# A second set of keys made by VectorE instead of TensorE, projections in 64-column halves, and a new order of small jobs

### What does this kernel compute?

```python
qkv = data @ W_qkv + b_qkv                         # data is layer-normed x
q, k, v = (each reshaped to n, l, 16, 64)
scores = jnp.einsum('nqhd,nkhd->nhqk', q, k)
attention = softmax(scores / sqrt(64), axis=3)
out = jnp.einsum('nhql,nlhd->nqhd', attention, v).reshape(n, l, 1024)
return out @ W_out + b_out
```

### What was edited?

VectorE makes the plain keys. The four key blocks of a stage lie in one row of seven blocks, `keys`: the leading parts of blocks 1, 2, 3 of differences, then block 0 (plain), then three blocks that VectorE makes by adding the difference in `misc` to the plain block before it. The maxima read blocks 3 to 6; stage 0 keeps its own projected keys. The products of the bf16 row transposes and of the output projection are each made as two with 64 stationary columns. `places` deals the jobs anew: keys in periods 0 and 1, `proj` in 3 and 6, the sums of odd halves in period 2 rather than 1, and two tiles of `v` in each of four stages rather than four in each of two.

```diff
     if p == 0:
-        early = [("ka", st + 1, 0)] if nxt else []
-        late = [("ka", st + 1, 1)] if nxt else []
+        early = [("kd", st + 1, 0)] if nxt else []
     elif p == 1:
-        early = [("proj", 2 * st - 2)] if st else [("bias_row", 0)]
-        late = [("sum", 2 * st - 1)] if st else [("bias_wide", 0)]
+        early = [("kd", st + 1, 1)] if nxt else []
     elif p == 2:
         early = [("q", st + 1, 0)] if nxt else []
-        late = [("v", 4 * st)] if st < 2 else []
+        late = [("sum", 2 * st - 1)] if st else [("bias_row", 0)]
     elif p == 3:
-        early = [("kd", st + 1, 0)] if nxt else []
+        early = [("proj", 2 * st - 2)] if st else []
         late = [("row", 2 * st + 1)]
     elif p == 4:
+        early = [("v", 2 * st)] if st < PAIRS // 2 else []
+    elif p == 5:
         early = [("q", st + 1, 1)] if nxt else []
-        late = [("v", 4 * st + 1)] if st < 2 else []
-    elif p == 5:
-        early = [("proj", 2 * st - 1)] if st else []
         late = [("sum", 2 * st)] if nxt else [("token_sum", 2 * st)]
     elif p == 6:
-        early = [("kd", st + 1, 1)] if nxt else []
-        late = [("v", 4 * st + 2)] if st < 2 else []
         if not nxt:
             second = [("token_proj", 2 * st)]
+        late = [("proj", 2 * st - 1)] if st else [("bias_wide", 0)]
     elif p == 7:
-        early = [("v", 4 * st + 3)] if st < 2 else []
+        early = [("v", 2 * st + 1)] if st < PAIRS // 2 else []
         late = [("row", 2 * st + 2)] if nxt else []
...
                 for t in range(TILES):
-                    last = nc.tensor.matmul(out[:, t * P:(t + 1) * P],
-                                            neg_max[:, t, :, :].rearrange("p h x -> p (h x)"), m.ident_bf[:, :],
-                                            start=True, stop=True)
+                    for h in range(2):
+                        last = nc.tensor.matmul(out[HALF[h], t * P:(t + 1) * P], neg_max[:, t, h, :], m.ident_bf[:, :],
+                                                start=True, stop=True)
...
                 for t in range(TILES):
-                    tok = slice(t * P, (t + 1) * P)
-                    last = nc.tensor.matmul(out[:, tok], heads_out[:, tok], w_out[:, half // 2, :],
-                                            start=True, stop=True)
+                    for j in range(2):
+                        tok = slice(t * P + j * HD, t * P + (j + 1) * HD)
+                        last = nc.tensor.matmul(out[HALF[j], t * P:(t + 1) * P], heads_out[:, tok], w_out[:, half // 2, :],
+                                                start=True, stop=True)
...
-                elif what == "ka":
-                    pe.wait_ge(s["w_split"], name[1] + 1)
-                    project_hi(take(name), name[1], name[2]).then_inc(s["misc_full"], 1)
-                else:
+                else:
+                    pe.wait_ge(s["w_split"], name[1] + 1)
                     project_qk(take(name), what, name[2]).then_inc(s["misc_full"], 1)
...
-                    last = nc.vector.tensor_tensor(lo[:, WIDE:BANK], misc[:, WIDE:BANK], hi[:, WIDE:BANK].bitcast(F32),
-                                                   ALU.subtract)
+                    nc.vector.tensor_tensor(lo[:, WIDE:BANK], misc[:, WIDE:BANK], of[:, lead_block(1)].bitcast(F32),
+                                            ALU.subtract)
+                    last = add_key_block(st, 1)
                 else:
-                    last = nc.vector.tensor_tensor(lo[:, C[1]], misc[:, :], hi[:, C[1]].bitcast(F32), ALU.subtract)
+                    nc.vector.tensor_tensor(lo[:, C[1]], misc[:, :],
+                                            of[:, lead_block(2).start:lead_block(3).stop].bitcast(F32), ALU.subtract)
+                    add_key_block(st, 2).then_inc(s["key_block_added"], 1)
+                    dve.wait_ge(s["key_block_added"], st)
+                    last = add_key_block(st, 3)
                 last.then_inc(s["misc_free"], 1)
+
+            def add_key_block(st, k):
+                of = keys[st % 2]
+                return nc.vector.tensor_tensor(of[:, sum_block(k)], misc[:, (k % 2) * WIDE:(k % 2 + 1) * WIDE],
+                                               of[:, sum_block(k - 1)].bitcast(F32), ALU.add)
```

More of the change, by code:

```diff
@@ L55, with block, lead_block, lead_tile @@
 HC = H1 // P
+KEY_BLOCKS = 7
+def block(n):
+    return slice(n * OWN, (n + 1) * OWN)
+def lead_block(k):
+    return block((k - 1) % 4)
+def lead_tile(kt):
+    at = lead_block(kt // 2).start + kt % 2 * P
+    return slice(at, at + P)
+def sum_block(k):
+    return block(3 + k)
 class Buffers:
@@ L173, in attention @@
         xT_hi, xT_lo = sb("xT_hi", [P, CHAIN_FROM + TOKENS], F32R), sb("xT_lo", [P, CHAIN_FROM + TOKENS], F32R)
-        q_hi, q_lo, kd_hi, kd_lo, ka = ([sb(f"{name}{b}", [P, TOKENS], F32R) for b in range(2)]
-                                        for name in ("q_hi", "q_lo", "kd_hi", "kd_lo", "ka"))
+        q_hi, q_lo, kd_lo = ([sb(f"{name}{b}", [P, TOKENS], F32R) for b in range(2)]
+                             for name in ("q_hi", "q_lo", "kd_lo"))
+        keys = [sb(f"keys{b}", [P, KEY_BLOCKS * OWN], F32R) for b in range(2)]
+        first_keys = sb("first_keys", [P, TOKENS], F32R)
         v = sb("v", [P, KEY_TILES, HEADS * HD])
@@ L344, in max_pair @@
                 for h in range(2):
-                    last = nc.tensor.matmul(out[:, h, :], q_hi[st % 2][HALF[h], tok], ka[st % 2][HALF[h], C[kc]],
-                                            start=True, stop=True)
+                    of = (first_keys[HALF[h], C[kc]] if st == 0 else
+                          keys[st % 2][HALF[h], sum_block(2 * kc).start:sum_block(2 * kc + 1).stop])
+                    last = nc.tensor.matmul(out[:, h, :], q_hi[st % 2][HALF[h], tok], of, start=True, stop=True)
                 return last
@@ L388, in score @@
                 restart = kt < 2
-                for part, (keys, queries) in enumerate(((kd_hi, q_hi), (kd_hi, q_lo), (kd_lo, q_hi))):
+                lead, rest = keys[b][:, lead_tile(kt)], kd_lo[b][:, tok]
+                for part, (k_part, queries) in enumerate(((lead, q_hi), (lead, q_lo), (rest, q_hi))):
                     for h in range(2):
-                        last = nc.tensor.matmul(out[:, h, :], keys[b][HALF[h], tok], queries[b][HALF[h], C[c]],
+                        last = nc.tensor.matmul(out[:, h, :], k_part[HALF[h], :], queries[b][HALF[h], C[c]],
                                                 start=restart and part == 0, stop=not restart and part == 2,
@@ L470, in in_pairs @@
                     taken(("q", st, c))
-                    taken(("ka", st, 1))
+                    pe.wait_ge(s["misc_free"], in_misc[("kd", st, 1)] + 1)
                 wait(pe, s["mx_free"], in_mx[name])
@@ L598, in keys_for_maxima @@
             def keys_for_maxima(ps, st, kc):
-                return nc.scalar.activation(ka[st % 2][:, C[kc]], ps[:, :], ACT.Identity, bias=b_qk[:, st, 1:2])
+                return nc.scalar.activation(first_keys[:, C[kc]], ps[:, :], ACT.Identity, bias=b_qk[:, st, 1:2])
             def lead_q(name):
@@ L611, in lead_k @@
                 if c == 0:
-                    nc.scalar.activation(kd_hi[st % 2][:, 0:WIDE], ps[:, 0:WIDE], ACT.Identity, bias=b_qk[:, st, 1:2])
-                    last = nc.scalar.copy(kd_hi[st % 2][:, WIDE:BANK], ps[:, WIDE:BANK])
+                    nc.scalar.activation(keys[st % 2][:, lead_block(0)], ps[:, 0:WIDE], ACT.Identity,
+                                         bias=b_qk[:, st, 1:2])
+                    last = nc.scalar.copy(keys[st % 2][:, lead_block(1)], ps[:, WIDE:BANK])
                 else:
-                    last = nc.scalar.copy(kd_hi[st % 2][:, C[1]], ps[:, :])
+                    last = nc.scalar.copy(keys[st % 2][:, lead_block(2).start:lead_block(3).stop], ps[:, :])
                 last.then_inc(s["k_lead"], 1)
@@ L657, in fetch @@
                     lead_k(name)
-                elif what == "ka":
-                    keys_for_maxima(got(name), name[1], name[2]).then_inc(s["misc_free"], 1)
                 elif what == "v":
@@ L805, in rest_k @@
                 _, st, c = name
-                hi, lo = kd_hi[st % 2], kd_lo[st % 2]
+                of, lo = keys[st % 2], kd_lo[st % 2]
                 dve.wait_ge(s["k_lead"], 2 * st + c + 1)
@@ L809, in rest_k @@
                     nc.vector.scalar_tensor_tensor(out=lo[:, 0:WIDE], in0=misc[:, 0:WIDE], scalar=b_qk[:, st, 1:2],
-                                                   in1=hi[:, 0:WIDE].bitcast(F32), op0=ALU.add, op1=ALU.subtract)
-                    last = nc.vector.tensor_tensor(lo[:, WIDE:BANK], misc[:, WIDE:BANK], hi[:, WIDE:BANK].bitcast(F32),
-                                                   ALU.subtract)
-                else:
-                    last = nc.vector.tensor_tensor(lo[:, C[1]], misc[:, :], hi[:, C[1]].bitcast(F32), ALU.subtract)
```

(38 more changed lines are left out.)

### What did one profiled run look like?

How to read it: one execution, slowest core, us unless ns; L and a number is a source line. 1 busy time by engine, 2 the same in 40 slices (tenths; PEclk the granted TensorE clock), 3 DMA queues, 4 the chain that set the end, 5 groups by cost and what they waited for, 6 DMA issues and landing times.

```text
span 484.0 us, 7367 instructions; the slowest of 8 cores (482.1 to 484.0 us)
## 1 busy us (share of the span) xinstructions
PE 456.9 (94%) x2733; PEld 240.0 (50%) x2733; DVE 287.3 (59%) x545; ACT 255.3 (53%) x384; POOL 317.5 (66%) x187
## 2 busy tenths in 40 slices
PE   3989999999999999999999999999998899979995
PEld 1455444554444544544544544454464453525895
DVE  6765555556565665656565575655469556693433
ACT  3764655555654644555464565544544665412654
POOL 4447697786979798798979879797984947000000
PEclk9999999999999999999999999999999999989998
DMA  4200001021010101104110100100001930000000
GB/s 109 43 13 0 2 1 34 18 45 31 4 39 8 34 3 29 28 9 80 5 33 5 32 24 2 35 2 22 24 1 30 233 87 1 1 0 1 2 1 11
DMA packets 30935, 13.07 MB, mean 27 GB/s; under 512 B 17450, under 2 KB 27828, under 8 KB 30900
## 3 DMA queue, kind: packets, MB, share of 16 engines
q1 hardware_dynamic: 30900, 12.60, 11.6%
HBM read 12.34 MB, written 0.19 MB: 26 GB/s over the span
## 4 chain that ended last, share of the span: by engine, by line
PE 87%; DVE 6%; ACT 3%; POOL 1%; issue 1%; DMA 1%; SPq 0%; POOLq 0%; DVEq 0%
PE pv L412 25%; PE scores L391 18%; PE mx L345 10%; PE misc L448 3%; PE misc L323 3%; PE misc L422 2%; PE C_half L92 2%; PE misc L325 2%; PE misc L324 2%; PE A_half L1598 2%; PE scores L397 1%; PE B_half L1598 1%; PE B_half L1470 1%; PE misc L318 1%; PE misc L364 1%
## 5 line engine op out<-in xcount | busy, mean ns | idle before, releaser
L1032 POOL TENSOR_TENSOR key_sum<-key_sum,probs 128x1024 f32<-128x1024 f32 (+1 forms) x96 | 222.7, 2320 | 24.1 <-ACT probs L643 14.2
L792 DVE TENSOR_REDUCE maxima<-mx 128x2 f32<-128x1024 f32 x120 | 146.9, 1225 | 116.7 <-PE mx L345 116.6
L643 ACT ACTIVATE probs<-scores 128x1024 f32<-128x1024 f32 x128 | 124.4, 1023 | 65.5 <-PE scores L391 53.2
L412 PE MATMUL pv<-probs,v 128*64 128x512 f32 x512 | 123.8, 605 | 0.0
L345 PE MATMUL mx<-ka,q_hi 64*128 64x512 f32 x248 | 63.2, 506 | 0.0
L412 PEld LDWEIGHTS pv<-probs,v 128*64 128x64 f32 x512 | 31.1, 136 | 54.5 <-issue 46.7
L391 PE MATMUL scores<-q_hi,kd_hi 64*128 64x512 f32 x256 | 54.0, 417 | 0.0
L391 PE MATMUL scores<-q_lo,kd_hi 64*128 64x512 f32 x256 | 50.5, 389 | 0.0
L391 PE MATMUL scores<-q_hi,kd_lo 64*128 64x512 f32 x256 | 50.5, 389 | 0.0
L345 PEld LDWEIGHTS mx<-ka,q_hi 64*128 64x128 f32 x248 | 23.3, 184 | 42.9 <-issue 22.3
L1032 POOL TENSOR_TENSOR key_sum<-probs 128x1024 f32<-128x1024 f32 (+1 forms) x16 | 37.1, 2317 | 5.4 <-ACT probs L643 5.4
(11 more groups left out here) (341 smaller groups left out, 637.5 us busy)
## 6 DMA issues: line engine op xcount, KB each, us to landing
inv_sum<-inv_sums SPq DMA_DIRECT2D x28, 128.0 KB, 3.2
w_raw<-in_L_ffn_W_dram SPq DMA_DIRECT2D x8, 256.0 KB, 6.2
w<-in_L_ffn_W_dram SPq DMA_DIRECT2D x8, 256.0 KB, 7.8
w_raw<-in_L_attn_W_qkv_dram SPq DMA_DIRECT2D x8, 128.0 KB, 2.9
sum_cols<-row_sum SPq DMA_DIRECT2D x56, 1.0 KB, 1.7
x<-in_L_attn_data_dram SPq DMA_DIRECT2D x4, 128.0 KB, 3.8
probs<-in_L_attn_W_qkv_dram SPq DMA_DIRECT2D x2, 256.0 KB, 5.6
w_out<-in_L_attn_W_out_dram SPq DMA_DIRECT2D x1, 512.0 KB
```

Source lines behind the costliest of these rows:

```text
L412: last = nc.tensor.matmul(pv[HALF[h], :], v[:, kt, cols], probs[:, u % RING, h, :], start=kt == 0, stop=kt == KEY_TILES - 1)
L643: nc.scalar.activation(probs[:, u % RING, :, :], scores[u % 2][:, :, :], ACT.Exp, scale=HD ** -0.5).then_inc(s["exp_done"], 1)
L792: nc.vector.tensor_reduce(maxima[:, i // 2, :, i % 2], mx[:, :, :], X, ALU.max).then_inc(s["mx_free"], 1)
L1032: nc.gpsimd.tensor_tensor(key_sum[half % 2][:, heads, :], old, probs[:, u % RING, heads, :], ALU.add).then_inc(s["keys_added"], 1)
```

### How long did it take before?

| what | value |
|---|---|
| time, median of three runs | 488.23 us (487.2 to 489.27) |
| the profiled execution: its own time | 485.96 us |
| its span on the slowest core | 484.0 us (482.1 to 484.0 over the cores) |
| granted TensorE clock, mean of a core | 0.990 to 0.995 |
| busy share: TensorE, weight loads, VectorE, ScalarE, GpSimd | 94%, 50%, 59%, 53%, 66% |
| TensorE idle between 100 and 380 us, all waits together | 3.9 us (2.2 + 1.5 + 0.2) |

### What happened to the run time?

New time over old: 1.017, so slower.

| what | before | after |
|---|---|---|
| time, median of ten runs each | 487.55 us | 496.18 us |
| ratio after / before, 95% interval | | 1.017 (1.0149 to 1.0191) |
| the profiled execution: its own time | 485.96 us | 497.04 us |
| its span, slowest core | 484.0 us | 495.3 us |
| span, median of the cores of each die | 483.6, 483.3 us | 492.4, 492.3 us |

A forecast was written before the change was run, and what follows sets the result against it. The prediction took TensorE, busy 94% of the span, to bound the kernel where the change acts. Its terms, 6.0 + 2.1 - 1.5 = 6.6 us saved, gave 481.6 us, with a range of 477.5 to 486.0 us.

The forecast's parts named there:

- what leaves TensorE's queue comes off the end nearly whole: TensorE, busy 94% of the span, waits only 3.9 us between 100 and 380 us, so removed work should shorten the end.
- 8.1 us less work: On TensorE: 6.0 us from the plain-key products plus 2.1 us from the output projection in halves.
- 1.5 us of new waits: Taken back for short new waits on the misc bank, where period 3's row must wait for VectorE to add the projection.
- The two plain-key products per stage, 6.0 us: On TensorE, two products in each of seven stages leave the queue; fourteen at 0.43 us are 6.0 us, the main term.
- The output projection in 64-column halves: On TensorE, sixteen halves take 0.94 us, not 1.09; about 0.15 us saved in each of fourteen projections, 2.1 us.
- The adds on VectorE at about 0.41 us: Three added adds of 256 columns per stage on VectorE, 8.7 us in all, on an engine 59% busy.
- Neither sets the end: VectorE, 59% busy with 8.7 us of adds more, and ScalarE, losing fourteen copies, do not set the end time.
- The strongest way to the other side: Late odd-half sums delay GpSimd, then ScalarE's raw; 2 us per stage loses 14 us. Slower by over 0.5%: chance 0.07.

### Why was the prediction wrong?

**The main cause.** Of the changed places, one costs all that was lost and more: the sums of odd halves are made late in period 2 of a stage instead of period 1. VectorE takes their reciprocal in period 3, between the two maxima. In the kernel before it starts 7.27 us after TensorE began the sums (213.47 to 220.74) and finds them there. In the changed kernel the way through ScalarE and four small DMAs takes 4.77 us (221.58 to 226.35), so about 2.5 us were to spare, and the move took away a period of about 5. VectorE now waits 2.4 to 4.2 us in each of seven stages, 20.3 us in all. The second maximum, its negation and the projection's add stand behind the reciprocal, and the row transposes on TensorE wait for them, 12.9 us in all. With the sums alone put back the kernel took 481.06 us, against 496.18 as changed and 487.56 before; with only the late sums added to the kernel before it took 499.51.

**In order.** VectorE does not pass over the waiting reciprocal: no work starts on it between 223.91 and 226.35 us, although the second maximum's scores took TensorE from 223.97 to 224.46. The Trainium skill's page "PSUM — Partial Sum Buffer", section "Engine vs sequencer instructions", says that the queues of ScalarE, VectorE and GpSimd are strictly first in, first out. The trace agrees with that rule.

**Step by step.**

- That what leaves TensorE's queue comes off the end nearly whole: right for the work taken away. With the sums back in place the kernel gained 6.5 us; the sum of the forecast was 6.6, of 8.1 us less work and 1.5 us of new waits. In the profiled executions TensorE's busy time fell by 7.3 us (456.9 to 449.6) and its idle time grew by 1.8 (27.1 to 28.9).
- The two plain-key products per stage, 6.0 us: they are gone, and the run with the sums put back agrees with that size, though no run took them away alone.
- The output projection in 64-column halves, forecast at 0.94 us instead of 1.09: it measured 0.93 (224.39 to 225.32).
- The adds on VectorE at about 0.41 us: 0.415 in the trace. They hold the shared bank longer, and TensorE waited 2.5 us for that in the run with the sums put back; 1.5 us had been taken back for all new waits.
- "Neither sets the end", said of VectorE, which is 59% busy: this is the step that failed. A busy share says how much work an engine has, not what stands at the head of its queue. VectorE is 59% busy after the change as well. Only the projection's add in period 3 was thought of as a new wait; the reciprocal in the same period, and that the moved sums feed it, was not followed. In place of 1.5 us of short waits TensorE waited 12.9 us for the row's inputs, because VectorE stood still at that reciprocal for 20.3 us.
- The strongest way to the other side, about 495 us by the late sums, came near the 496.18 us in time, but by luck, as most of the loss took another path. It went through GpSimd's wait for the inverted sums and ScalarE's refill of `raw`, at 2 us per stage. The wait of 3.10 us that it started from belongs to an even half, whose sums stayed in place; the odd half of that stage waited 1.56 us before and 7.20 after. The path is there: with VectorE's reciprocal moved behind the row's work and the sums still late the kernel took 485.92 us, 4.9 us above the 481.06 with the sums in place, and ScalarE waited 25.3 us for GpSimd there. But that is about 0.7 us per stage, and 10.3 of the 15.1 us lie in VectorE's order.

**The clock** adds to the loss. In the changed kernel TensorE's granted clock fell after its two longest waits for the row, 3.17 us that ended at 95 us and 2.76 us that ended at 273 us. The stretch behind the first, and those around the second, show it (window, TensorE's busy time, granted clock, DMA share, GB/s):

```profile
95.13:102.00 6.87, 6.87 (x39) 0.75 0.42 105
...
258.00:265.60 7.60, 7.60 (x45) 1.00 0.00 1
265.60:274.00 8.40, 5.64 (x52) 0.93 0.03 3
274.00:280.90 6.90, 6.90 (x32) 0.59 0.30 59
```

A clock of 0.59 of full speed is a mix of the two levels, 1.2 and 2.4 GHz. Behind the wait of 1.39 us that ended at 228.59 us it stayed at 1.00. The length of the wait does not decide alone: in the kernel before with only the sums late it stayed at 1.00 behind a wait of 1.92 us and fell to 0.68 in the 5.3 us behind one of 1.77 us. Over the span the granted clock of the dies fell from 0.993 and 0.992 to 0.985 and 0.984, an estimated 3.4 us (0.007 of 492 us). On the profiled core the price can be read off: from the row to the next half's sums TensorE took 12.18 us behind the first of the two waits (95.13 to 107.31) and 10.65 for the same jobs a stage later (140.66 to 151.31), and 12.50 us behind the second (273.52 to 286.02) against 9.75 a stage later (318.52 to 328.27). That is 4.3 us together, part of the 15.1 between this kernel and the one with the sums put back, and part of the 10.3 won by moving the reciprocal is clock won back. But the clock is not the cause: with the projection moved out of period 3 and the sums still late the profiled cores showed 0.988 to 0.993, and the kernel was no faster, 497.26 us.

### What carries over to other kernels?

When a job moves by one place, follow its result to the first engine that waits for it in order, and list what stands behind that wait: an engine that is 59% busy can hold the one that is full. Read the slack from the trace, here the time between the sums and the reciprocal that needs them, and keep the consumer at least that far behind. If the producer has to be late, move the consumer behind the work that others wait for; with the sums still late, that alone took this kernel from 496.18 to 485.92 us.

### What did the runs show of the hardware?

The four DMAs of 1 KB take 2.44 us to be issued one after another on SyncE's queue, and the sums reach VectorE 3.64 us after ScalarE's copy ended (222.71 to 226.35), though each lands 1.7 us after its own issue in the median. The row transposes as eight halves take as long as four whole ones: 0.32 us to the next start (205.90 to 206.22), against 0.33 before (224.08 to 224.41).
